# Dense attention scores contracted over 32 partitions a head, on four PSUM banks

**Trace summary.** How to read it: one execution, slowest core, us unless ns; L and a number is a source line. 1 busy time by engine, 2 the same in 40 slices (tenths; PEclk the granted TensorE clock), 3 DMA queues, 4 the chain that set the end, 5 groups by cost and what they waited for, 6 DMA issues and landing times.

```text
span 493.7 us, 9082 instructions
## 1 busy us (share of the span) xinstructions
PE 383.9 (78%) x2630; PEld 348.7 (71%) x2631; DVE 266.8 (54%) x625; ACT 260.5 (53%) x673; POOL 257.3 (52%) x292
## 2 busy tenths in 40 slices
PE   6753529999729665969899999997983836999990
PEld 5651329999629354849798898986963636999990
DVE  5684014555217263884978768799661513555550
ACT  4634026767326334564779778684423322767660
POOL 5267730000640672675767748456888573445451
PEclk9999758999959796996999999999576877999997
DMA  9972211222212164344344631404113331542210
GB/s 267 390 190 78 72 43 53 65 73 69 75 48 64 39 139 107 80 93 87 86 87 91 156 83 19 87 2 86 63 67 105 98 110 41 161 123 73 58 38 5
DMA packets 82315, 45.34 MB, mean 92 GB/s; under 512 B 47068, under 2 KB 77278, under 8 KB 82032
## 3 DMA queue, kind: packets, MB, share of 16 engines
q1 hardware_dynamic: 77168, 34.31, 27.5%
q0 software_dynamic: 4832, 10.51, 6.7%
q10 hardware_dynamic: 288, 0.19, 0.2%
HBM read 24.48 MB, written 20.88 MB: 92 GB/s over the span
## 4 chain that ended last, share of the span: by engine, by line
PE 41%; DVE 16%; issue 11%; another core or an unknown queue 10%; POOL 9%; SPq 7%; ACT 2%; DMA 1%; ACTq 0%; POOLq 0%; DVEq 0%
PE bank L1425 14%; PE bank L1416 12%; POOL late L557 3%; PE bank L1503 3%; SPq L414 3%; DVE osh L1163 2%; DVE nmax L1124 2%; PE bank L1538 2%; POOL part L383 2%; PE bank L1407 1%; SPq L411 1%; PE bank L1382 1%; PE bank L1484 1%; POOL late_rows_d L537 1%
## 5 line engine op out<-in xcount | busy, mean ns | idle before, releaser
L1425 PE MATMUL bank<-wo,hT 128*128 x624 | 90.0, 290 | 36.3 <-ACT hT L696 36.3
L1425 PEld LDWEIGHTS bank<-wo,hT 128*128 128x128 f32 x624 | 80.0, 201 | 38.5 <-issue 38.4
L1062 DVE TENSOR_SCALAR hT<-bank 128x512 f32<-128x512 f32 x78 | 53.9, 691 | 87.9 <-remote 44.6
L690 ACT ACTIVATE fcb<-fc 128x512 f32 x78 | 48.9, 629 | 81.0 <-PE bank L1416 46.1
L1416 PE MATMUL bank<-xT,fcb 128*128 128x128 f32 x624 | 87.3, 285 | 3.5 <-issue 2.7
L1416 PEld LDWEIGHTS bank<-xT,fcb 128*128 128x128 f32 x624 | 80.3, 201 | 4.1 <-issue 2.9
L557 POOL DMA_INDIRECT late<-y_d,slot x32 | 30.8, 963 | 67.7 <-DMA y_d<-ys 58.4
L548 POOL DMA_INDIRECT out_rows<-late x39 | 38.3, 983 | 40.3 <-DVE late L1071 20.8
L785 ACT ACTIVATE PT<-bank 128x384 f32<-128x384 f32 (+1 forms) x56 | 28.9, 515 | 47.2 <-PE bank L1513 38.5
L696 ACT ACTIVATE hT<-hT 128x512 f32<-128x512 f32 x78 | 48.9, 627 | 6.5 <-DVE hT L1062 5.1
L776 ACT ACTIVATE late<-bank,nmax 128x128 f32<-128x128 f32 (+2 forms) x128 | 46.5, 409 | 7.5 <-DVE nmax L1124 6.7
(11 more groups left out here) (169 smaller groups left out, 725.2 us busy)
## 6 DMA issues: line engine op xcount, KB each, us to landing
ks<-k_d SPq DMA_DIRECT2D x32, 192.0 KB, 3.1
late_rows_d<-hT SPq DMA_DIRECT2D x5, 1028.0 KB, 7.6
rows_d<-late SPq DMA_DIRECT2D x2, 1280.0 KB
xs<-rows_d SPq DMA_DIRECT2D x20, 128.0 KB
xs<-late_rows_d SPq DMA_DIRECT2D x20, 128.0 KB
y_d<-ys SPq DMA_DIRECT2D x39, 64.0 KB
fc<-in_w_fc SPq DMA_DIRECT2D x1, 2048.0 KB
k_d<-qkg SPq DMA_DIRECT2D x8, 192.0 KB
```

What stands on the lines that cost most here:

```text
L690: act.activation(fcb[:, v, :], fc[:, ds(e, 1), :].rearrange("p e h -> p (e h)"), ACT.Copy)
L1062: nc.vector.tensor_scalar(hT[:, v, :, :].rearrange("p k c -> p (k c)"), bank[v][:, :], 0.0, None, ALU.max).then_inc(r_s, 1)
L1425: mm = pe.matmul(bank[OUT_BANK[f] + v][:, 0:128], hT[:, v, k, :], wo[:, ds(e, 1), k, :], start=(k == 0), stop=(k == KT - 1))
```

**Timings so far.**

| what | value |
|---|---|
| median of 3 runs | 499.26 us (494.22 to 514.11) |
| profiled execution, its own time | 495.52 us |
| its span | 493.7 us |
| TensorE busy | 383.9 us (78%), 2630 matmul records |
| VectorE busy | 266.8 us (54%) |
| ScalarE busy | 260.5 us (53%) |
| GpSimd busy | 257.3 us (52%) |
| mean granted TensorE clock | 0.889 |

**Computes.**

```python
windows = [max(4, 128 // 2 ** h) for h in range(16)]      # 16 heads of 8 channels
qk = layernorm(x) @ Wqk + bqk
q, k = split(qk);  v = k
mask = (j <= i) & (j > i - windows[h])
att = softmax(where(mask, q @ k.T / sqrt(8), -inf))
out = att @ v
gated = out * softmax(layernorm(x) @ Wgate + bgate)
x = x + gated @ Wproj + bproj
```

**Modification.** Each head's scores contract over its own 32 partitions, so one copy of the queries, each head on its own partitions, is enough. Each unit writes two PSUM banks, even heads to one and odd heads to the other, banks 0 and 1 or 7 and 2 in turn. Each head has its own mask product, which contracts over 128 partitions as before. In unit 0 the second pair of heads waits for the first. To free banks 7 and 2, the queries, the keys, the routing of the second mixture and the turned gated rows move to bank 5 (one of them to bank 6), the tile projections and the output projection move to bank 6, and VectorE's small temporaries move from PSUM to SBUF. The waits follow the banks. The query bias is gathered into one column by four small ScalarE copies. The order of the start of batch 0 is altered a little, and unit 0's maximum is taken by two instructions.

```diff
+SCORE_BANKS = ((0, 1), (7, 2))
+        operands = sb("operands", [128, 256])
...
-            small[n] = bank[2][:, a:a + w]
+            small[n] = operands[:, a:a + w]
...
-                return 0, [(h, h * 128, 128) for h in range(DENSE)]
+                return 0, [(h, h // 2 * 128, 128) for h in range(DENSE)]
...
-            return t, [(h, SCORE_AT[h][1], 128 + PREV[h]) for h in (2 * k, 2 * k + 1)]
+            return t, [(h, 0, 128 + PREV[h]) for h in (2 * k, 2 * k + 1)]
+        def scores_of(i, n, h):
+            return bank[SCORE_BANKS[(n + i) % 2][h % 2]]
...
-            def copy_queries(i, heads):
+            def copy_queries(i):
                 act.wait_ge(q_s, i + 1)
-                for h in heads:
-                    act.activation(qT[:, i % 2, h, :], bank[7][:, :], ACT.Identity, bias=bq4s[:, h:h + 1],
-                                   scale=const("head_scale")[:, h:h + 1]).then_inc(qkT_s, 1)
+                act.activation(qT[:, i % 2, :], bank[5][:, :], ACT.Identity, bias=bq[:, 0:1], scale=SCALE).then_inc(qkT_s, 1)
...
             def dense_keys(i):
-                pe.matmul(bank[6][:, :], wk4[:, :], xnT[:, i % 2, :], start=True, stop=True).then_inc(k_s, 1)
+                pe.wait_ge(qkT_s, 2 * i + 1)
+                pe.matmul(bank[5][:, :], wk4[:, :], xnT[:, i % 2, :], start=True, stop=True).then_inc(k_s, 1)
...
                 t, heads = unit(n)
-                s, u = bank[(n + i) % 2], i % 2
-                cols = heads[-1][1] + heads[-1][2]
-                a = 0 if n == 0 else DENSE * 128 + ((n - 1) % 2) * BANK_COLS[0]
-                pe.matmul(s[:, 0:cols], identb[:, :], maskb[:, a:a + cols], start=True, stop=False)
-                for h, a0, w in heads:
-                    mm = pe.matmul(s[:, a0:a0 + w], qT[:, u, h, t * 128:(t + 1) * 128],
-                                   kT[:, u, (t + 1) * 128 - w:(t + 1) * 128], start=False, stop=h == heads[-1][0])
+                u = i % 2
+                for g in range(0, len(heads), 2):
+                    for h, a0, w in heads[g:g + 2]:
+                        m = h * 128 if n == 0 else REST_AT[h]
+                        pe.matmul(scores_of(i, n, h)[:, a0:a0 + w], identb[:, :], maskb[:, m:m + w], start=True, stop=False)
+                    if g:
+                        pe.wait_ge(pair_s, i + 1)
+                    for h, a0, w in heads[g:g + 2][::-1]:
+                        own = slice(32 * h, 32 * h + 32)
+                        mm = pe.matmul(scores_of(i, n, h)[:, a0:a0 + w], qT[own, u, t * 128:(t + 1) * 128],
+                                       kT[own, u, (t + 1) * 128 - w:(t + 1) * 128], start=False, stop=True)
+                    if g + 2 < len(heads):
+                        mm.then_inc(pair_s, 1)
                 mm.then_inc(s_s, 1)
...
             def project(i):
                 pe.wait_ge(gT_s, i + 1)
+                pe.wait_ge(qkg_s, 2 * min(i + 3, B))
+                if i >= B - 2:
+                    pe.wait_ge(att_s, i)
```

More of the change, by code:

```diff
@@ L48 @@
 PREV = [min(w, 128) for w in WINDOWS[:DENSE]]
[L49 to L52, removed]
+REST_AT = [DENSE * 128 + sum(128 + v for v in PREV[:h]) for h in range(DENSE + 1)]
+SCORE_BANKS = ((0, 1), (7, 2))
 SLOTS = DENSE + 2
@@ L62 @@
 CONST = {"ident": 128, "below": 128, "first_of_ties": E, "block_no": max(max(n) for n in NBS), "full_blocks": MOST,
-         "token": N_TILES, "head_scale": DENSE, "mask_first": DENSE * 128, "mask_rest": sum(BANK_COLS), "light_mask": LIGHT * 8}
+         "token": N_TILES, "head_scale": DENSE, "mask_first": DENSE * 128, "mask_rest": REST_AT[DENSE] - REST_AT[0], "light_mask": LIGHT * 8}
 CONST_AT, _at = {}, 0
@@ L118, in macaron @@
         identb = sb("identb", [128, 128], bf16)
-        maskb = sb("maskb", [128, DENSE * 128 + sum(BANK_COLS)], bf16)
+        maskb = sb("maskb", [128, REST_AT[DENSE]], bf16)
         def const(name):
@@ L166, in macaron @@
         xnT = sb("xnT", [128, 2, 4 * 128])
-        bq4s = sb("bq4s", [128, DENSE])
-        qT = sb("qT", [128, 2, DENSE, 512])
+        bq = sb("bq", [128, 1])
         kT = sb("kT", [128, 2, 512])
-        early = qT[:, :, :, :].rearrange("p u h c -> p (u h c)")
+        early = sb("early", [128, 2 * DENSE * 512])
+        qT = early[:, 0:2 * 512].rearrange("p (u c) -> p u c", u=2)
         early_sq = early[:, 0:LN1[1].stop * C].rearrange("p (n c) -> p n c", c=C)
@@ L280, in macaron @@
         s_s = sem("dense_scores_ready")
+        pair_s = sem("first_pair_of_scores_ready")
         nmax_s = sem("dense_max_ready")
@@ L300, in macaron @@
         FILL = 8
-        PROJ_BANK = [7] * 5 + [5] + [7] * 2
         GATE_LATE = (1, 2, B - 2, B - 1)
         RUN = 2 * NP - 1
+        GATED_BANK = [5] * 5 + [6] + [5] * 2
+        CHOICE_BANK = 5
         FIRST = 13
@@ L748, in copy_batch @@
                 act.activation(xnT[:, i % 2, :], bank[6][:, :], ACT.Copy).then_inc(a_xT_s, 1)
-            def copy_queries(i, heads):
+            def copy_queries(i):
                 act.wait_ge(q_s, i + 1)
-                for h in heads:
-                    act.activation(qT[:, i % 2, h, :], bank[7][:, :], ACT.Identity, bias=bq4s[:, h:h + 1],
-                                   scale=const("head_scale")[:, h:h + 1]).then_inc(qkT_s, 1)
+                act.activation(qT[:, i % 2, :], bank[5][:, :], ACT.Identity, bias=bq[:, 0:1], scale=SCALE).then_inc(qkT_s, 1)
             def copy_keys(i):
                 act.wait_ge(k_s, i + 1)
-                act.activation(kT[:, i % 2, :], bank[6][:, :], ACT.Identity, bias=bk4[:, 0:1]).then_inc(qkT_s, 1)
+                act.activation(kT[:, i % 2, :], bank[5][:, :], ACT.Identity, bias=bk4[:, 0:1]).then_inc(qkT_s, 1)
             def dense_probs(i, n):
@@ L769, in dense_probs @@
                 for h, a0, w in heads:
-                    s, to = bank[(n + i) % 2], 128 * (P_SLOT[h + 1] + 1)
+                    s, to = scores_of(i, n, h), 128 * (P_SLOT[h + 1] + 1)
                     if 1 < h and 128 < w:
@@ L799, in copy_gated @@
                 act.wait_ge(gp_s, i + 1)
-                act.activation(gT, bank[6][:, :], ACT.Copy).then_inc(gT_s, 1)
+                act.activation(gT, bank[GATED_BANK[i]][:, :], ACT.Copy).then_inc(gT_s, 1)
             def slot_of(i, n):
@@ L812, in slot_of @@
                 if i >= 2 and n == 0:
-                    route_copy_batch(i - 2, 7)
+                    route_copy_batch(i - 2, 5)
                 if i + 1 < B:
-                    if n in (1, 2):
-                        copy_queries(i + 1, (2 * n - 2, 2 * n - 1))
+                    if n == 1:
+                        copy_queries(i + 1)
                     if n == 3:
@@ L856, in _ @@
             act.wait_ge(att_w_s, 16 * 12)
-            act.activation(bq4s[:, :], bq4[:, :], ACT.Copy, scale=SCALE).then_inc(bq_s, 1)
+            for h in range(DENSE):
+                own = slice(32 * h, 32 * h + 32)
+                act.activation(bq[own, 0:1], bq4[own, h:h + 1], ACT.Copy, scale=SCALE).then_inc(bq_s, 1)
             copy_batch(0)
-            act.wait_ge(bq_s, 1)
-            copy_queries(0, range(DENSE))
+            act.wait_ge(bq_s, DENSE)
+            copy_queries(0)
             copy_keys(0)
@@ L1110, in add_bias @@
                 nc.vector.tensor_tensor(qkg[:, i % 2, 2 * k:2 * k + 2, :],
-                                        bank[5][:, 0:2 * QKG].rearrange("p (t c) -> p t c", t=2),
+                                        bank[6][:, 0:2 * QKG].rearrange("p (t c) -> p t c", t=2),
                                         bqkg[:, :].unsqueeze(1).to_broadcast([128, 2, QKG]), ALU.add).then_inc(qkg_s, 1)
@@ L1117, in dense_max @@
                 t, heads = unit(n)
-                s = bank[(n + i) % 2]
                 if n == 0:
-                    mx = nc.vector.tensor_reduce(nmax[:, 0, :], s[:, :].rearrange("p (h k) -> p h k", h=DENSE),
-                                                 AX.X, ALU.max, negate=True)
+                    for h in (0, 1):
+                        s = scores_of(i, n, h)[:, 0:256].rearrange("p (g k) -> p g k", g=2)
+                        mx = nc.vector.tensor_reduce(nmax[:, 0, :].rearrange("p (g h) -> p h g", h=2)[:, h, :], s,
+                                                     AX.X, ALU.max, negate=True)
                 else:
                     for h, a0, w in heads:
-                        mx = nc.vector.tensor_reduce(nmax[:, t, h:h + 1], s[:, a0:a0 + w], AX.X, ALU.max, negate=True)
+                        mx = nc.vector.tensor_reduce(nmax[:, t, h:h + 1], scores_of(i, n, h)[:, a0:a0 + w], AX.X, ALU.max,
+                                                     negate=True)
                 mx.then_inc(nmax_s, 1)
@@ L1197, in attended @@
                 nc.vector.tensor_tensor(x[:, ds(i * 4, 4), :],
-                                        bank[PROJ_BANK[i]][:, :].rearrange("p (t c) -> p t c", t=4),
+                                        bank[6][:, :].rearrange("p (t c) -> p t c", t=4),
```

(42 more changed lines are left out.)

**Outcome.** The kernel now needs 4.2% more time.

The changed kernel takes 520.3 us (median of 10 executions, 510.97 to 530.41), the kernel before 501.4 us (median of 10, 491.17 to 514.11). The ratio is 1.0415, with a 95% interval of 1.0305 to 1.0525: about 4% slower. Executions of one kernel fall into a faster and a slower group, and the ratios in this document compare the faster ones, so they can differ from the ratio of the medians. The execution profiled here took 533.8 us, longer than any of the ten, so its granted clock is lower than usual: 0.81 on average, where the ten had 0.81 to 0.84 and the profiled kernel before 0.89.

The account below looks back on a forecast made before the run. TensorE was taken to bound the attention stage; a likely net gain of 0.5 us a batch over about seven batches gives 3 to 4 us, and vanished ScalarE copies perhaps 1 us more: 495 us, range 484 to 511.

Parts of the forecast that it names:

- That TensorE bounds the stage: Attention stage: TensorE bounds the time where the change acts, busy 49.48 of the 50 us from 250 to 300.
- ScalarE's work: Three ScalarE copies of 512 columns a batch vanish, off the path; may give another 1 us in the early batches.
- Full clock: Attention stage: TensorE read at full clock from 250 to 300 us; a batch of 512 tokens takes 20.0 us.
- The slack of the other engines: Attention stage, 250 to 300 us: ScalarE has 12 us and VectorE 11.8 us to spare.
- The net gain of 0 to 1 us a batch on TensorE: TensorE's units: net 0 to 1 us a batch, likely 0.5, over about seven batches: 3 to 4 us.
- Pairing: Products of two heads run beside each other; the shorter could vanish, 0.3 us a wide and 0.25 us a narrow unit.
- The second mask product: Each unit on TensorE has one more mask product, costing another 0.11 us or so.
- the change between 128 and 32 rows: TensorE changes twice a unit between 128 and 32 rows; no row prices it, 0.1 us a unit allowed.
- The rival I named: Row-grouping switches empty TensorE and expose weight loads, 4 us a batch, about 512 us; slower by over 2%: 0.22.
- Shared banks and new waits: Part of the rival: shared banks add waits on top of the TensorE switches; no size of their own given.

**Why the prediction was wrong.**

The forecast was 495 us, a small gain from TensorE, with a range of 484 to 511 us; the kernel took 520.3 us, 4% more than before.

**The main cause** is twofold. One: the change moves VectorE's small temporaries from PSUM to SBUF, where its products stand still while GpSimd's run (the collision, below). With only that done to the kernel before, it takes 516.3 us, ratio 1.0438 (1.0218 to 1.0657), against 1.0415 for the whole change. Two: the dense scores contract over 32 partitions in place of 128. With the collision reduced (GpSimd's products shortened) the changed kernel still takes 522.0 us; the same kernel with the contraction over 128 partitions takes 503.9 us, ratio 1.0064 (1.0006 to 1.0121). Both causes end in the same place, TensorE's clock: from 235 to 335 us it was 1.00 in the kernel before, 0.90 with the temporaries alone, 0.85 with the narrow contraction and shortened products, 0.97 with shortened products and the wide contraction. The first cause is enough alone. That the second is, is likely but not shown: shortening GpSimd's products frees the product of 48 columns, but one of 32 columns then met GpSimd's next operation (1.00 us), and TensorE still waited 1.0 us in that batch. The narrow contraction with the temporaries back in PSUM was not run.

**They do not add up.** With either one taken away or reduced alone the time stays: 522.7 us with the contraction over 128 partitions and the temporaries in SBUF, 522.0 us with the narrow contraction and shortened products. A likely reason, not tested by itself, is that a TensorE at half clock arrives later and hides VectorE's delay: its waits for the gated rows between 200 and 350 us came to 6.8 us with the contraction over 128 partitions, and to 1.9 us in the changed kernel.

**That TensorE bounds the stage** was right for the kernel before: 97.60 of 100 us busy from 235 to 335 us. ScalarE's work fell by 13.5 us as meant, but no gain from it shows.

**Full clock was taken for granted.** The forecast read the clock of 1.00 from the trace before and priced everything at it, with no term for a clock that the change itself would lower. This step failed, and with the largest error. In the profiled execution of the changed kernel the clock was 0.77 from 235 to 335 us, and with GpSimd's products shortened still 0.85; 0.85 instead of 1.00 over 100 us is some 15 us of work at full clock (an estimate).

**The slack of the other engines was taken as safe.** I read that VectorE had 11.8 us of 50 to spare and put the move of the temporaries at nothing, without a reason; this step failed as well. An average of slack doesn't protect a step with a consumer waiting. With the temporaries moved alone, the product of 48 columns, whose rows TensorE needs next, went from 0.21 to 1.04 us, ending with a product of GpSimd, and TensorE's wait went from 0.24 to 1.95 us in one batch. That batch took 21.7 us at full clock instead of 20.0. In another, where GpSimd's products were over in time, the product took 0.23 us and the batch 19.8. The clock fell to 1.2 GHz after two waits, of 0.99 and 1.91 us, and stayed there for some 15 us. The second of them is for the next batch's projections, and the kernel before has one of 1.46 us there, without a fall. The Trainium skill, "SBUF — State Buffer", section "Who interferes with whom", says that a VectorE instruction with two inputs in SBUF contends with a GpSimd instruction that reads SBUF, and that the later one stands still until the other is done. By that rule, the traces agree: 1.04 us with both inputs in SBUF, 0.21 us with one in PSUM under the same GpSimd products, 0.21 us with both in SBUF and the GpSimd products over.

**The net gain of 0 to 1 us a batch on TensorE** failed even at full clock: the seven units of a batch take 6.1 us, before 6.0. The forecast's own terms, added up, didn't give it either: 0.9 to 2.1 us won, against about 1.0 us for nine more mask products and 0.7 us for the changes between 128 and 32 rows, make -0.8 to 0.4. Pairing worked as forecast: it is worth 0.31 us in a wide unit and 0.24 us in a narrow one (1.23 to 0.92 and 0.93 to 0.69 us, with every head on the same 32 partitions and then in pairs). The second mask product costs next to nothing in these units, 0.02 and 0.04 us where I gave it 0.11: with two mask products and 128 partitions they take 0.97 and 0.69 us, with one 0.95 and 0.65 us. (The first unit, with three more mask products and its wait, pays 0.27 us.) The term that was too small is the change between 128 and 32 rows. Without pairs a wide unit takes 1.23 us on 32 partitions and 0.97 us on 128, a narrow one 0.93 and 0.69: about 0.25 us a unit where I allowed 0.1. The Trainium skill, "TensorEngine Tiling (Array Packing)", section "Key Properties", says that changing the tiling mode drains TensorE. The traces fit it in that time is lost at both changes, 0.09 us before the scores and 0.17 us behind them. They can't show the emptying itself, since the ends of matmuls are modelled and the scores still overlap the next work by 0.07 us (320.56 + 0.70 against 321.19).

**The rival I named**, switches that empty TensorE, 4 us a batch and 512 us, had the right side for the wrong reason, and that its time came nearer than the forecast is luck. It gave a switch 0.3 us, twice a unit; both together cost about 0.25 us, and pairing wins that back. What costs is the clock. With all heads on the same 32 partitions the kernel took 562.8 us, at a clock of 0.73 with TensorE never idle in the profile. Whether the clock falls because only 32 rows work or because of the short stops at each switch, which the modelled ends of the matmuls can hide, stays open. 64 partitions a head took 523.8 us and can't tell, since the collision was still in it.

**Shared banks and new waits** were part of that rival and matter little: with the contraction over 128 partitions and GpSimd's products shortened they leave 0.6%, at most 1.2% by the interval. With the temporaries in PSUM, the contraction over 128 partitions and one bank a unit, the clock was 1.00 from 235 to 335 us and a batch took 20.5 to 20.6 us instead of 20.0; the ratio there, 1.0232 (0.9944 to 1.0520), decides nothing.

**What to carry to other kernels.**

A temporary's place is part of its cost: before moving a VectorE operand from PSUM to SBUF, look in the timeline at what GpSimd runs at that moment and who waits for the result. On TensorE, read busy time together with the granted clock and the number of records: 48.17 busy us of 50 with 260 records at 0.67 is less work than 49.48 with 372 at 1.00. And where removing one suspect changes nothing, try removing two: causes that meet in the same bound hide each other.

**What was not expected of the hardware.**

The granted clock fell to 1.2 GHz with no idle time shortly before it when the work between 128-row products was contracted over 32 rows: at 310 us, with GpSimd's products shortened, in a window of 2.00 of 2.00 us busy, 14 us after the last wait (clock 1.00, then 0.52). In the kernels that contract over 128 rows every fall from 235 to 335 us began in a wait of TensorE or within 3 us of its end, as at 292 us after a wait of 1.11 us that ended at 289.80. But not every wait was followed by one: after 1.95 us, ending at 297.63 in the kernel with only the temporaries moved, the clock stayed at 1.00. Doubling the mask products of 128 rows did not bring the clock back (531.0 us, clock 0.83 from 235 to 335 us), though the collision was in that run too. And a product of 48 columns on VectorE lasted until a GpSimd product of 384 columns ended, 1.04 us instead of 0.21.
